# Paged history in row pairs: a DRAM copy of the written blocks, one gather for two batches, and a front in steps

## The chip, the cores and the metric

One NeuronCore of one Trainium2 chip runs the whole program; the other cores do nothing. The metric is device time in microseconds (us) of one execution, the median of several runs. PE is TensorE, DVE VectorE, ACT ScalarE, POOL GpSimd, SP SyncE.

## What is computed

Four layers, each added to its input `x` of 32 batches (B) by 32 tokens (T) by 256. The first three are small: a base product with a low-rank adapter chosen by batch, and two 32x32 token mixers whose weights are chosen by batch. The fourth is attention over a paged cache, and it is what matters here:

```python
slot = pos // BLOCK                       # pos = kv_lens + token, BLOCK = 16
off = pos % BLOCK
blk = jnp.take_along_axis(block_tables, slot, axis=1)
k_blocks = k_blocks.at[blk, :, off, :].set(k.transpose(0, 2, 1, 3))
v_blocks = v_blocks.at[blk, :, off, :].set(v.transpose(0, 2, 1, 3))
k_all = k_blocks[block_tables]...
v_all = v_blocks[block_tables]...
scores = jnp.einsum('bghtd,bgsd->bghts', qg, k_all) * SCALE
allowed = (kpos <= pos) & (kpos > pos - WINDOW)        # WINDOW = 128
o = softmax(where(allowed, scores, -inf)) @ v_all
```

The block tables are random, so batches share blocks: a batch writes its 32 new keys and values into up to three blocks, and another batch may read them as its history, or overwrite them. Of two writers of one row the last one counts. So every history row has to be looked up among the new rows, and so has every new row itself.

## The kernel before

**Layout.** 1024 tokens are 8 tiles of 128 rows, a tile being four batches. A cache row (one position, keys and values of all four groups) is 1 KB. The loop at the end goes over batches, one history of 128 rows each.

**Front, to about 60 us.** DVE looks up block numbers (L563 to L601) and makes `hist_idx`, one column of 128 row numbers for each batch. Then it finds, for 40 columns (32 of history, 8 of own tokens), which new row, if any, replaces each row: ACT squares distances to 96 written runs (`distances`, L438), POOL compares (`within`, L373), DVE picks the last writer (`find`, L639 and L642), each over 128x960 values four times; the result is `patch_idx` (L692). POOL also issues the history gathers (`gather`, L363), builds the rotation tables (L409) and adds the identity to `bd2` (L402), which the mixers need. PE runs the adapter product for all eight tiles (L858, L860; call it lora), the mixer products between them (L867, two of them), and then, tile by tile, the mixed input transposed (`mix`, L878) with keys and values (L893), and then queries (L902) with the mixed input (L910). ACT empties PSUM after each. ACT's sine (L432) and the switch to square roots (L434) lie ahead of the lora loop. DVE rotates the keys in four steps of two tiles (`rotate`, L661 to L672; semaphore `v_k`).

**Hand-over.** SP writes the new keys and values to `new_rows` in DRAM (L326). POOL, when all four writes have landed and `patch_idx` is there, runs `patch(i)` for each tile: one indirect DMA that replaces own rows in `qkv` (L378), and for each of its four batches one that replaces history rows in `hist` (L384; indices out of bounds leave the row alone). 20 gathers are issued ahead (`AHEAD`), the other 12 between the patches (`LATE`).

**Loop.** For step n, PE computes the scores of batch n (L964 mask, L966), transposes the keys of batch n+2 (`step_in`, L944, waiting for `s_patch[n+2]`) and the probabilities of batch n (L948), and multiplies values (L1005); once a group of four, it brings in queries (L921), new keys (L933, waiting for `s_own`), new probabilities (L981, L982), new values (L990) and the output product (L1022). DVE takes maxima (L743), ACT exponentials (L503) and copies (L493). Stores go out on SP (L329).

**The order** on each engine is written out by hand; each engine runs its list strictly in order, and semaphores join them. `ring` (scores' buffers) and the 40-column search share one piece of SBUF.

Of the kernel before, what the change touches and what calls it, by code (L numbers as in the profile page):

```python
# [61 lines left out]
BIAS = float(1 << 17)  # L62
# [11 lines left out]
for _name, _n in (("ident", P), ("slot", SLOTS), ("look", LOOK), ("target", 3), ("offset", NCOL),  # L74
                  ("t", 1), ("inv", HALF), ("same", P), ("pick", 4 * TILES), ("adapter", 1),
                  ("order", RUNS * B), ("key", WINDOW), ("group", P), ("t_eye", T),

                  ("q_scale", HD), ("k_scale", HD), ("scaling", 1)):
    CONST[_name] = (_at, _n)
    _at += _n  # L80
CONST_W = _at


INTS = {"lens_col": (0, NCOL), "lens_rb": (NCOL, 1), "w1_idx": (NCOL + 1, 1), "w2_idx": (NCOL + 2, 1),
        "adapter_idx": (NCOL + 3, B), "table": (NCOL + 3 + B, SLOTS)}
INTS_W = NCOL + 3 + B + SLOTS
# [4 lines left out]
def constants():  # L91
# [10 lines left out]
    put("look", np.arange(LOOK)[None])  # L102
    put("target", (p // B)[:, None] + 4 * np.arange(3)[None] - BACK)
    put("offset", np.concatenate([np.repeat(p[:, None], B, 1), np.repeat(WINDOW + p[:, None] % T, TILES, 1)], 1))
# [3 lines left out]
    rb = np.arange(4 * TILES)  # L108
    put("pick", (p[:, None] // B == rb[None] // TILES) & ((p[:, None] % B) // BT == rb[None] % TILES))
    put("adapter", (p // R)[:, None])  # L110
    i, b = np.arange(RUNS * B) // B, np.arange(RUNS * B) % B
    put("order", (T * b + BLOCK * i)[None] + BIAS - 0.5)
# [6 lines left out]
def mask_constants():  # L119

    t, key = np.arange(T)[:, None], np.arange(KEYS)[None]
    band = np.where((key > t) & (key <= t + WINDOW), 0.0, MASKED)
    sel = np.zeros((2, 32, B, G, T))
    sel[0] = np.eye(T)[:, None, None, :]
    sel[1] = np.eye(B)[:, :, None, None]

    return [(v.astype(np.float32).view(np.uint32) >> 16).astype(np.uint16) for v in (band, sel.reshape(64, B * P))]
# [11 lines left out]
def cond_resid_kernel(nc, ints, const, low, xT, WbT, W1T, W2, WqkvT, WoT, cache, band, select,  # L139
                      new_rows, w1_rows, w2_rows, out):  # L140
    with ExitStack() as ctx:
# [11 lines left out]
        low_sb = sb("low_sb", [P, LOW_W])  # L153
        lens_dyn = sb("lens_dyn", [64, 1])
        xT_sb = sb("xT_sb", [P, C, TOK])
# [4 lines left out]
        sel_sb = sb("sel_sb", [P, B, P], BF16)  # L160
# [6 lines left out]
        look_all = sb("look_all", [P, 3, P])  # L167
        look_own = sb("look_own", [P, 3, 4 * TILES])
        ones = sb("ones", [P, P])
        eps = sb("eps", [P, 1])  # L170
        inblk = sb("inblk", [P, NCOL], I32)
        place = sb("place", [P, NCOL], I32)
        slot_of = sb("slot_of", [P, NCOL], I32)
        off_of = sb("off_of", [P, NCOL], I32)
        hit = sb("hit", [P, LOOK, NCOL])
        block_of = sb("block_of", [P, NCOL])
        row_of = sb("row_of", [P, NCOL])
        hist_idx = sb("hist_idx", [P, B], I32)
        run_lo = sb("run_lo", [P, RUNS, B])
        run_hi = sb("run_hi", [P, RUNS, B])  # L180
        run_shift = sb("run_shift", [P, RUNS, B])
        run_sum = sb("run_sum", [P, RUNS * B])
        run_len = sb("run_len", [P, RUNS * B])
        run_reach = sb("run_reach", [P, RUNS * B])
        best = sb("best", [P, NCOL])
        nobody = sb("nobody", [P, NCOL])
        patch_idx = sb("patch_idx", [P, NCOL], I32)
# [16 lines left out]
        w1_sb = sb("w1_sb", [B, T * T])  # L204
        w2_sb = sb("w2_sb", [B, T * T])
        bd1 = sb("bd1", [P, TILES, P])
        bd2 = sb("bd2", [P, TILES, P])
        M_sb = sb("M_sb", [P, TILES, P])
        x1 = sb("x1", [P, TILES, D])
        x3T = sb("x3T", [P, TILES, C, P])  # L210

# [10 lines left out]
        hist = sb("hist", [P, B, 2 * KW])  # L222
        qbd = sb("qbd", [P, 2, HH * BT, G, T])
# [3 lines left out]
        rdiag = sb("rdiag", [P, 2, BT * HH, T])  # L227


        shared = sb("shared", [P, 8 * (HH * KEYS + STEP_W + T)])  # L230
        Pr = shared[:, 0:8 * HH * KEYS].rearrange("p (n h k) -> p n h k", n=8, h=HH)
        ring = shared[:, 8 * HH * KEYS:].rearrange("p (n k) -> p n k", n=8)
        above = shared[:, 0:NCOL * RUNS * B].rearrange("p (n j) -> p n j", n=NCOL)
        Pr_new = sb("Pr_new", [P, 2, HH, BT, T])
        PTbd = sb("PTbd", [P, 2, G, BT, HH, T])
        rsum_wide = sb("rsum_wide", [P, 2, BT * HH * T])
        oT = sb("oT", [P, 2, HH, BT, T])
        res = sb("res", [P, 2, D])
# [17 lines left out]
        s_new = sem("s_new")  # L256
        s_hist = [sem(f"s_hist{b}") for b in range(B)]
        s_own = [sem(f"s_own{g}") for g in range(TILES)]
        s_patch = [sem(f"s_patch{b}") for b in range(B)]
# [5 lines left out]
        g_chain, g_ang, g_rot, g_B2, g_run = map(sem, ("g_chain", "g_ang", "g_rot", "g_B2", "g_run"))  # L265
        v_look, v_ang, v_idx, v_run, v_patch, v_wb, v_zm, v_scale, v_M, v_dyn = map(sem, (
# [39 lines left out]
        def _(sp):  # L306
# [5 lines left out]
            for got, gathered, rows, wrote in ((s_w1g, w1_sb, w1_rows, s_w1d), (s_w2g, w2_sb, w2_rows, s_w2d)):  # L312
                sp.wait_ge(got, 16)
                sp.dma_start(rows, gathered[:]).then_inc(wrote, 16)
# [19 lines left out]
        def _(pool):  # L334
# [41 lines left out]
            def patch(i):  # L376
# [5 lines left out]
                for b in range(BT * i, BT * i + BT):  # L382
# [5 lines left out]
                    if b in LATE:  # L388
                        gather(AHEAD + LATE.index(b))

# [711 lines left out]
```

## Time and profile before

| | us |
|---|---|
| median of three runs | 155.7 (155.28 to 157.61) |
| span of the profiled execution | 154.2 |
| first scores (step 0) start | 73.3 |
| last scores (step 31) start | 142.9 |
| PE busy, share of span | 124.4, 81% |
| POOL busy, share of span | 100.2, 65% |

The span runs from the first to the last instruction of one profiled execution. Read it in three stretches: the front up to about 60 us, the hand-over through DRAM to 73 us, the loop to 143 us with its tail. A time such as "L964 at 73.29" is a start, counted from the start of the span. A granted clock of 1.00 is 2.4 GHz on PE, 0.50 is 1.2 GHz. In the rows, a bracket gives the idle time just before an instruction and what ended it.

### The profile page before, as it was taken

How to read it: one execution, taken by the hardware profiler on the slowest of the kernel's cores; microseconds unless marked ns; L12 is line 12 of the kernel's file. 1: busy time of each engine (PE TensorE's matmuls, PEld its weight loads, DVE VectorE, ACT ScalarE, POOL GpSimd, SP SyncE). 2: the span in 40 equal slices, each digit the busy share in tenths (PEclk: the TensorE clock that was granted, in tenths of full speed). 3: DMA queues.
4: the chain of work that ended last, by engine and by line, in shares of the span. 5: the costliest groups of instructions: out<-in, count | busy, mean ns of one | idle time of the engine just before them, and what ended most of it. 6: DMA issues, size and time to landing. Idle time of an engine off the chain costs nothing.

```text
span 154.2 us, 2812 instructions
## 1 busy us (share of the span) xinstructions
PE 124.4 (81%) x864; PEld 89.6 (58%) x864; DVE 99.8 (65%) x237; ACT 91.6 (59%) x317; POOL 100.2 (65%) x97
## 2 busy tenths in 40 slices
PE   0089589999989999903978769499969979899973
PEld 0064145457669888701957557387747757577741
DVE  0789964923927899850576776566788776556652
ACT  3003596333467878950778866827867786587920
POOL 5698289965048777777877777877777777740000
PEclk9999965555999999985579999869999999999999
DMA  5993451000001389631111212132231212200011
GB/s 166 426 306 70 66 172 34 0 0 2 0 4 47 98 181 297 233 104 37 49 43 38 52 45 70 40 88 54 62 79 36 95 48 69 80 20 34 0 40 68
DMA packets 9214, 12.92 MB, mean 84 GB/s; under 512 B 4605, under 2 KB 6801, under 8 KB 9008
## 3 DMA queue, kind: packets, MB, share of 16 engines
q0 software_dynamic: 3552, 6.12, 14.3%
q1 hardware_dynamic: 5088, 3.97, 8.6%
q10 hardware_dynamic: 560, 2.65, 5.1%
q8 instruction: 7, 0.11, 0.3%
q14 instruction: 7, 0.06, 0.1%
HBM read 13.96 MB, written 2.36 MB: 106 GB/s over the span
## 4 chain that ended last, share of the span: by engine, by line
PE 32%; POOL 30%; issue 15%; DVE 10%; DMA 10%; ACT 1%; POOLq 1%; ACTq 0%; DVEq 0%
POOL hist L384 16%; PE bank L858 8%; POOL hist L363 7%; PE bank L860 5%; PE bank L893 5%; POOL qkv L378 4%; DMA hist<-cache,hist_idx 3%; PE bank L1022 3%; DMA new_rows<-qkv 2%; DMA ints_sb<-ints 2%; PE bank L867 2%; PE bank L966 2%; PE bank L878 2%; DMA hist<-new_rows,patch_idx 2%; PE bank L1005 1%
## 5 line engine op out<-in xcount | busy, mean ns | idle before, releaser
L384 POOL DMA_INDIRECT hist<-new_rows,patch_idx x32 | 33.8, 1055 | 9.8 <-issue 9.5
L363 POOL DMA_INDIRECT hist<-cache,hist_idx x32 | 31.6, 988 | 12.3 <-issue 8.8
L503 ACT ACTIVATE shared<-bank,negmax 128x160 f32<-128x160 f32 x64 | 24.7, 390 | 16.8 <-DVE negmax L743 16.2
L743 DVE TENSOR_REDUCE negmax<-bank 128x2 f32<-128x320 f32 x32 | 15.7, 490 | 15.6 <-PE bank L966 14.7
L966 PE MATMUL bank<-shared,qbd 128*128 128x160 f32 x128 | 24.9, 321 | 0.0
L966 PEld LDWEIGHTS bank<-shared,qbd 128*128 128x128 f32 x128 | 21.4, 209 | 0.5 <-issue 0.3
L493 ACT COPY shared<-bank 128x384 f32<-128x384 f32 (+2 forms) x36 | 15.8, 442 | 7.0 <-PE bank L944 4.9
L858 PE MATMUL bank<-Wb_sb,xT_sb 128*128 128x256 f32 x32 | 13.3, 557 | 2.5 <-DVE Wb_sb L624 2.5
L944 PE MATMUL bank<-cst,hist 128*128 128x128 f32 x32 | 9.8, 307 | 6.6 <-DMA hist<-new_rows,patch_idx 6.2
L373 POOL TENSOR_TENSOR shared<-run_reach,shared 128x960 f32<-128x960 f32 x4 | 8.9, 2226 | 9.1 <-ACT shared L438 9.0
L639 DVE SCALAR_TENSOR_TENSOR shared<-shared,run_shift 128x960 f32<-128x960 f32 x4 | 9.4, 2352 | 6.9 <-POOL shared L373 6.9
L503 ACT ACTIVATION_READ_ACCUMULATOR shared<-bank,negmax 128x1 f32 x64 | 12.5, 196 | 0.0
L948 PE MATMUL bank<-cst,shared 128*128 128x128 f32 x64 | 12.3, 274 | 0.0
L858 PEld LDWEIGHTS bank<-Wb_sb,xT_sb 128*128 128x128 f32 x32 | 7.9, 272 | 7.4 <-DVE Wb_sb L624 3.4
L964 PE MATMUL bank<-maskr,sel_sb 128*128 128x320 bf16 x32 | 10.4, 326 | 1.8 <-ACT qbd L515 1.5
L438 ACT ACTIVATE shared<-run_sum,row_of 128x96 f32<-128x96 f32 x40 | 11.6, 364 | 0.0
L944 PEld LDWEIGHTS bank<-cst,hist 128*128 128x128 f32 x32 | 4.8, 151 | 9.9 <-issue 7.2
L444 ACT COPY x<-bank 128x256 f32<-128x256 f32 x8 | 3.0, 370 | 11.7 <-PE bank L860 11.7
L378 POOL DMA_INDIRECT qkv<-new_rows,patch_idx x8 | 8.2, 1026 | 2.4 <-issue 2.4
L1022 PE MATMUL bank<-Wo_sb,oT 128*128 128x256 f32 x32 | 9.7, 435 | 0.0
L1005 PE MATMUL bank<-shared,hist 128*32 128x64 f32 x256 | 9.6, 230 | 0.0
L833 PE MATMUL bank<-low_sb 128*128 128x64 f32 x8 | 2.0, 428 | 8.5 <-DMA low_sb<-low 8.5
(135 smaller groups left out, 268.0 us busy)
## 6 DMA issues: line engine op xcount, KB each, us to landing
xT_sb<-xT ACTq DMA_DIRECT2D x1, 1024.0 KB, 7.8
new_rows<-qkv SPq DMA_DIRECT2D x4, 256.0 KB, 4.0
out<-res SPq DMA_DIRECT2D x8, 128.0 KB, 1.7
low_sb<-low SPq DMA_DIRECT2D x1, 640.0 KB, 7.2
cst<-const ACTq DMA_DIRECT2D x1, 533.5 KB, 4.0
Wqkv_sb<-WqkvT ACTq DMA_DIRECT2D x1, 512.0 KB, 11.0
hist<-cache,hist_idx POOLq DMA_INDIRECT x32, 2.9
sel_sb<-select ACTq DMA_DIRECT2D x1, 512.0 KB
```

Source lines behind the costliest of these rows:

```text
L363: nc.gpsimd.indirect_dma_start(hist[:, b, :], None, cache, bass.IndirectOffsetOnAxis(ap=hist_idx[:, b:b + 1].bitcast(U32), axis=0)).then_i ...
L378: nc.gpsimd.indirect_dma_start(qkv[:, i, QW:], None, new_rows, bass.IndirectOffsetOnAxis(ap=patch_idx[:, B + i:B + i + 1].bitcast(U32), ax ...
L384: nc.gpsimd.indirect_dma_start(hist[:, b, :], None, new_rows, bass.IndirectOffsetOnAxis(ap=patch_idx[:, b:b + 1].bitcast(U32), axis=0), bo ...
L438: nc.scalar.activation(above[:, c, :], run_sum[:], ACT.Square, scale=-0.5, bias=row_of[:, c:c + 1]).then_inc(a_near, 1)
L493: nc.scalar.copy(ring[:, (m + 2) % 8, cols], step_ps[m % 2][:, cols]).then_inc(a_step, 1)
L503: nc.scalar.activation(Pr[:, n % 8, h, :], S_ps[n % 2][:, h, :], ACT.Exp, bias=negmax[:, n % 4, h:h + 1], accum_out=esum[:, g % 2, HH * j ...
L743: nc.vector.tensor_reduce(negmax[:, n % 4, :], S_ps[n % 2], AX_X, ALU.max, negate=True).then_inc(v_max, 1)
L858: nc.tensor.matmul(x1_ps[i % 3], xT_sb[:, c, rows], Wb_sb[:, c, :], start=(c == 0), stop=False)
L944: last = nc.tensor.transpose(ps[:, HH * WINDOW:], hist[:, m + 2, 0:KW], cv("ident"))
L948: last = nc.tensor.transpose(ps[:, WINDOW * h:WINDOW * h + WINDOW], Pr[:, (m - 2) % 8, h, 0:WINDOW], cv("ident"))
L966: last = nc.tensor.matmul(S_ps[n % 2][:, h, :], qbd[:, g % 2, BT * h + j, :, :].rearrange("p g t -> p (g t)"), ring[:, n % 8, HH * WINDOW: ...
L1022: last = nc.tensor.matmul(res_ps[g], oT[:, g % 2, h, :, :].rearrange("p b t -> p (b t)"), Wo_sb[:, h, :], start=(h == 0), stop=(h == HH - 1))
```

## The change

- **DRAM copy.** The 96 blocks that are written (three per batch) are read early into SBUF with one indirect DMA on POOL (96 rows of 16 KB, into space of `hist`), and SP writes them to `fresh` in DRAM (1.57 MB). New rows are scattered into that copy by POOL, one indirect DMA per tile (`scatter(i)`, after `v_k` i//2+1), a row beaten by a later writer going out of bounds. `new_rows` and SP's four writes are gone.
- **Row pairs.** `gather(m)` fetches 2 KB pairs of rows for batches 2m and 2m+1 (64 pairs each) into `pairs`: 16 gathers, all issued ahead, instead of 32. `patch(m)` replaces pairs out of `fresh`: 16 instead of 32. `own(i)` reads eight tiles as before. SP then spreads each patched pair tile into `hist`, two DMAs per pair tile, 32 in all, each released by `s_patch[m]`; the loop waits for `s_keys`.
- **Index search.** A pair belongs to one block, so history needs only the number of the written block it lies in, out of 96; own rows need the last writer (8 columns by 96). ACT and POOL have no part in it any more.
- **Front in steps.** PE and ACT run lora tile i, mix tile i-2 and new keys and values of tile i-3 in one loop; the mixers follow lora tiles 1 and 2. DVE does the whole search before the rotation angles; ACT has the sine in its step i = 3, with the square-root table behind it.
- **Odds and ends.** The memsets of `qbd` and `PTbd` move from POOL to DVE; the mask selector is loaded small (64 KB) and widened by DVE; `const` grows from 1067 to 1451 columns (533.5 to 725.5 KB); several buffers share space.

```diff
 @block.sync
+            sp.wait_ge(s_fresh_in, 16)
+            sp.dma_start(fresh.rearrange("(j r) k -> j (r k)", r=BLOCK), fresh_sb).then_inc(s_fresh, 16)
+            def keys_to_rows(m):
+                sp.wait_ge(s_patch[m], 16)
+                for h in range(2):
+                    sp.dma_start(hist[:, 2 * m + h, :],
+                                 pairs[h:P:2, m, :]).then_inc(s_keys[2 * m + h], 16)
-                sp.dma_start(new_tiles[:, 2 * j:2 * j + 2, :], qkv[:, 2 * j:2 * j + 2, QW:]).then_inc(s_new, 16)
+            for m in range(10):
+                keys_to_rows(m)
+            for i in range(3):
+                store(i)
+                keys_to_rows(10 + 2 * i)
+                keys_to_rows(11 + 2 * i)
+            for i in range(3, TILES):
+                store(i)
 @block.gpsimd
+            pool.wait_ge(v_fresh, 1)
+            nc.gpsimd.indirect_dma_start(
+                fresh_sb, None, cache.rearrange("(n r) k -> n (r k)", r=BLOCK),
+                bass.IndirectOffsetOnAxis(ap=fresh_of[:].bitcast(U32), axis=0)).then_inc(s_fresh_in, 16)
             pool.wait_ge(v_idx, 1)
-            for b in range(BT):
-                gather(b)
-            within(0)
+            for m in range(5):
+                gather(m)
             pool.wait_ge(s_bd2, 16 * BT)
             nc.gpsimd.tensor_tensor(bd2[:], bd2[:], free(cv("ident"), (0, TILES), (1, P)), ALU.add).then_inc(g_B2, 1)
-            within(1)
+            for m in range(5, PAIRS):
+                gather(m)
 ...
-            within(2)
-            within(3)
-            for b in range(BT, AHEAD):
-                gather(b)
-            pool.wait_ge(v_patch, 1)
-            pool.wait_ge(s_new, 16 * (TILES // 2))
+            pool.wait_ge(v_patch, 3)
+            pool.wait_ge(s_fresh, 16)
             for i in range(TILES):
-                patch(i)
+                scatter(i)
+            pool.wait_ge(s_new, 16 * TILES)
+            for i in range(TILES):
+                patch(2 * i)
+                own(i)
+                patch(2 * i + 1)
 @block.scalar
+            for i in range(TILES + 3):
                 if i < TILES:
+                    x1_out(i)
+                if 2 <= i < TILES + 2:
+                    x3T_out(i - 2)
+                if i == 3:
+                    act.wait_ge(v_ang, 1)
+                    nc.scalar.activation(cossin[:], ang[:], ACT.Sin).then_inc(a_sin, 1)
+                    act.wait_ge(v_look, 1)
+                    nc.scalar.activation(unread[:], eps[:], ACT.Sqrt)
+                if i >= 3:
+                    kv_out(i - 3)
+                if i in (6, 8, 10):
+                    k_root((i - 6) // 2)
 @block.vector
+            link(nc.vector.tensor_tensor(meets, free(run_mid[:], (0, TILES), (1, NRUN)),
+                                         free(own_row[:], (1, TILES), (0, NRUN)), ALU.subtract))
+            link(nc.vector.tensor_tensor(meets, meets, meets, ALU.mult))
+            link(nc.vector.tensor_tensor(meets, meets, free(run_reach[:], (0, TILES), (1, NRUN)), ALU.is_lt))
+            dve.wait_ge(p_M, 1)
+            nc.vector.tensor_tensor(M_sb[:, 0:4, :], M_ps[0], bd2[:, 0:4, :], ALU.add).then_inc(v_M, 1)
+            link(nc.vector.tensor_tensor(meets, meets, free(cv("order"), (0, TILES), (1, NRUN)), ALU.mult))
+            link(nc.vector.tensor_reduce(best[:], meets, AX_X, ALU.max))
 ...
+            nc.vector.tensor_copy(sel_sb[:].rearrange("p b (g t) -> p b g t", g=G),
+                                  free(sel_t[:], (T, B), (0, G), (1, T))).then_inc(v_dyn, 1)
 @block.tensor
+            for i in range(TILES + 3):
+                if i < TILES:
+                    lora(i)
+                if i in (1, 2):
+                    mixer(i - 1)
+                if i == 1:
+                    pe.wait_ge(v_at, 1)
+                    spread(pair_at_ps, fresh_pair)
+                    nc.tensor.matmul(own_at_ps, cv("same"), fresh_own[:], start=True, stop=True).then_inc(p_at, 1)
+                if 2 <= i < TILES + 2:
+                    mix(i - 2)
+                if i >= 3:
+                    new_kv(i - 3)
 ...
-                    pe.wait_ge(s_patch[m + 2], 16)
+                    pe.wait_ge(s_keys[m + 2], 16)
```

## Rows read from the trace of the kernel before

**Rows 1.** Timeline of POOL: start, duration, engine, line, operation; first and last patch issue.
```profile
67.78 1.02 POOL L378 DMA_INDIRECT qkv<-new_rows,patch_idx  x1 [0.30 <-issue]
...
135.95 1.01 POOL L384 DMA_INDIRECT hist<-new_rows,patch_idx  x1 [0.31 <-issue]
```

**Rows 2.** Timeline of PE in the loop: scores of steps 0, 13, 17 and 31.
```profile
73.29 0.43 PE L964 MATMUL bank<-maskr,sel_sb 128*128 128x320 bf16 x1
...
103.27 0.31 PE L964 MATMUL bank<-maskr,sel_sb 128*128 128x320 bf16 x1
...
111.33 0.31 PE L964 MATMUL bank<-maskr,sel_sb 128*128 128x320 bf16 x1
...
142.85 0.31 PE L964 MATMUL bank<-maskr,sel_sb 128*128 128x320 bf16 x1
```

**Rows 3.** Windows: length, then busy us and count of PE, PEld, DVE, ACT, POOL, clock, DMA.
```profile
8.00:20.00 12.00, 9.07 (x24) 4.88 (x24) 11.01 (x29) 4.50 (x9) 8.42 (x9) 1.00 0.55 135
20.00:36.00 16.00, 15.99 (x34) 8.83 (x35) 8.30 (x5) 9.01 (x34) 12.70 (x10) 0.52 0.16 47
...
74.00:84.00 10.00, 8.51 (x47) 7.29 (x46) 7.34 (x18) 7.82 (x30) 7.87 (x8) 0.76 0.19 49
...
104.00:114.00 10.00, 9.92 (x110) 7.41 (x108) 7.36 (x20) 7.38 (x29) 7.55 (x9) 1.00 0.25 71
```

**Rows 4.** Timeline of PE: first products, lora tile 0, first new keys.
```profile
8.45 1.97 PE L833 MATMUL bank<-low_sb 128*128 128x64 f32 x8 [8.45 <-DMA low_sb<-low]
...
20.01 1.34 PE L858 MATMUL bank<-Wb_sb,xT_sb 128*128 128x256 f32 x4 [2.48 <-DVE Wb_sb L624]
...
70.59 0.48 PE L933 MATMUL bank<-cst,qkv 128*128 128x128 f32 x1 [4.81 <-DMA qkv<-new_rows,patch_idx]
```

**Rows 5.** The chain that ended last, PE in the front: start, length, line.
```profile
25.64 2.00 PE bank L858 x4
27.64 1.15 PE bank L860 x2
...
39.03 1.09 PE bank L867 x8
40.12 0.87 PE bank L858 x4
40.99 0.63 PE bank L860 x2
...
47.26 0.44 PE bank L878 x4
...
52.95 1.95 PE bank L893 x8
```

**Rows 6.** Timeline of DVE in the front: angles, a small operation, the search, last key rotation.
```profile
9.45 1.90 DVE L584 TENSOR_SCALAR turns<-turns 128x256 f32<-128x256 f32 x1 [0.51 <-POOL turns L358]
11.39 1.34 DVE L587 SCALAR_TENSOR_TENSOR ang<-turns,ang 128x256 f32<-128x256 f32 x3
...
17.31 0.20 DVE L599 SCALAR_TENSOR_TENSOR row_of<-block_of,off_of 128x40 f32<-128x40 f32 x1
...
25.20 5.49 DVE L639 SCALAR_TENSOR_TENSOR shared<-shared,run_shift 128x960 f32<-128x960 f32 x1 [3.50 <-POOL shared L373]
...
41.19 1.15 DVE L639 SCALAR_TENSOR_TENSOR shared<-shared,run_shift 128x960 f32<-128x960 f32 x1
...
59.81 0.28 DVE L672 TENSOR_TENSOR qkv<-same,cross 128x128 f32<-128x128 f32 x1
```

**Rows 7.** Timeline of ACT: the sine and the table load behind it.
```profile
15.79 0.42 ACT L432 ACTIVATE cossin<-ang 128x256 f32<-128x256 f32 x1
16.23 1.28 ACT L434 ACT_TABLE_LOAD   x1
```

**Rows 8.** DMA: issues (count, size, us to landing); queue 1 (packets, MB, share).
```profile
hist<-new_rows,patch_idx POOLq DMA_INDIRECT x32, 2.5
w_rows<-w_sb SPq DMA_DIRECT2D x2, 128.0 KB, 1.9
...
q1 hardware_dynamic: 5088, 3.97, 8.6%
```

More of the change, by code:

```diff
@@ L119, in mask_constants @@
 def mask_constants():
[L121 to L127, printed above, removed]
+    row, key = np.arange(2 * T)[:, None], np.arange(KEYS)[None]
+    band = np.where((row > T) | ((key >= row) & (key < row + WINDOW)), 0.0, MASKED)
+    sel = np.repeat(np.eye(B)[:, :, None], T, 2).reshape(B, B * T)
+    return [(v.astype(np.float32).view(np.uint32) >> 16).astype(np.uint16) for v in (band, sel)]
 def free(ap, *dims):
@@ L313, in _ @@
                 sp.wait_ge(got, 16)
-                sp.dma_start(rows, gathered[:]).then_inc(wrote, 16)
+                sp.dma_start(rows, gathered).then_inc(wrote, 16)
             sp.wait_ge(z_bd, 2)
@@ new lines, in _ @@
+            nc.vector.scalar_tensor_tensor(out=pair_idx[:], in0=stepped[:], scalar=float(BLOCK // 2), in1=half_off[:],
+                                           op0=ALU.mult, op1=ALU.add).then_inc(v_idx, 1)
+            dve.wait_ge(s_wb, 16)
+            for c in range(C):
+                w = Wb_sb[:, c, P * c:P * c + P]
+                nc.vector.tensor_tensor(w, w, cv("ident"), ALU.add).then_inc(v_wb, 1)
+            link(nc.vector.tensor_scalar(mask0[:], iv("adapter_idx", slice(0, ER)), cv("adapter", slice(0, ER)),
+                                         cv("scaling", slice(0, ER)), ALU.is_equal, ALU.mult))
@@ new lines, in _ @@
+            for m in range(3):
+                last = nc.vector.scalar_tensor_tensor(out=same_block[:, m, :], in0=run_ps, scalar=looked[:, m:m + 1],
+                                                      in1=cv("weight"), op0=ALU.is_equal, op1=ALU.mult)
+            link(last)
+            link(nc.vector.tensor_reduce(fresh_at[:], same_block, AX_X, ALU.max))
+            nc.vector.tensor_tensor(fresh_pair[:], free(cv("pick_pair"), (0, 3), (1, PAIRS)),
+                                    free(fresh_at[:], (1, 3), (0, PAIRS)), ALU.mult)
@@ L645, in _ @@
[L645 to L650 removed]
+            link(nc.vector.tensor_tensor(sel_t[0:2 * T, :, :], free(cv("later", slice(0, 2 * T)), (0, B), (1, T)),
+                                    free(odd_all[0:2 * T, :], (1, B), (0, T)), ALU.is_equal))
@@ L653, in rotate @@
+            nc.vector.tensor_scalar(maskr[rows, 0:WINDOW], cv("key", rows), lens_dyn[rows, 0:1], MASKED,
+                                    ALU.is_lt, ALU.mult).then_inc(v_dyn, 1)
             def rotate(w, heads, j, steps=range(4)):
@@ L828, in _, with spread @@
         def _(pe):
+            def spread(ps, wide):
+                for i in range(2):
+                    chunks = range(2 + i)
+                    for m in chunks:
+                        at = SHIFTS + BLOCK * i - 4 * BLOCK * m
+                        last = nc.tensor.matmul(ps[i], cv("spread")[:, at:at + P], wide[:, m, :],
+                                                start=(m == 0), stop=(m == chunks[-1]))
+                return last
+            pe.wait_ge(v_look, 1)
+            spread(pair_ps, look_pair)
+            nc.tensor.matmul(own_ps, cv("same"), look_own[:], start=True, stop=True)
+            nc.tensor.matmul(run_ps, ones[:], look_run[:], start=True, stop=True).then_inc(p_look, 1)
             pe.wait_ge(s_low, 16)
```

473 lines of the change are left out of this document (246 added, 227 removed).

## Prediction

> **What bounds the kernel now.** I read the page's chain first, then POOL's timeline, then PE's in the loop, then windows for the clock, and last DVE and ACT in the front.
>
> In the loop, POOL hands out the histories. From its first to its last patch issue it does 52 issues (8 own, 32 patches, 12 late gathers) in 68.2 us, 1.34 us each [rows 1]. Steps 0 to 31 of the scores take 69.6 us, 2.24 us a step [rows 2], hardly more than POOL's list. PE is close behind: from step 13 to step 17, where nothing waits, four steps take 8.06 us, 2.02 each [rows 2], and the window around them has PE busy 9.92 of 10 us at the full clock [rows 3]. So the loop is POOL's by a tenth only; PE is the next bound.
>
> Before the loop, scores start at 73.29 although the last key rotation ends at 60.1 [rows 2, 6]: the rest is the way through DRAM and POOL's list. Before that, PE sets the pace, and much of it at the low clock: from 20 to 36 us it is busy all the time with a granted clock of 0.52 [rows 3], after standing idle for 2.48 us until 20.01 [rows 4]. At the low clock a lora tile costs 2.00 + 1.15 = 3.15 us, at the full one 0.87 + 0.63 = 1.5 us [rows 5].
>
> **Loop.** After the change POOL has 24 issues left for 32 batches: 24 x 1.34 = 32 us, half of PE's time, and it has them ahead. A 2 KB pair has as many descriptors as a 1 KB row; bounds: the 1.34 us of rows 1, or, if an issue is paid by the byte, twice that (a rival below). SP adds 32 spreads, well under one per step. So the loop falls to PE's pace: 31 x 2.02 = 62.5 instead of 69.6, a gain of 7.1. Below: 0, if the page's other waits take over; above: a little more, since the first steps lack value products. On SP, spreads 10 to 15 stand behind stores 0 to 2 (steps 11, 15, 19), and are first needed at step 18: no wait. The tail from 142.85 to 154.2, 11.4 us, stays.
>
> **Front, up to lora.** DVE's first lookup waits for `const`; its 192 KB more cost about 1 us, and the two memsets put before it on DVE hide behind that load (if the cover goes: about 2 us each). The lookup products now come first on PE: 14 records. Small records cost there 1.97 / 8 = 0.25 each [rows 4], so 3.5 us, from about 8.0 to 11.5. PE's other products before lora are the 9.07 us that it was busy from 8 to 20 [rows 3] less about 2 for the old lookups: 7.1, which ends at 18.6. DVE has `pair_idx` at about 12.5 (some 25 small operations at 0.20 [rows 6]), adds the identity to the base weights once they are there (about 14, later than before by the 1.57 MB block read, 1 to 2 us), and so lora starts at 18.6 without the 2.48 us of idleness. I take it at the full clock. Two lora tiles, 3.0; mixer 0, 1.1; six index products, 1.5; lora, mixer 1, mix: 3.0; two steps of lora, mix and keys at 1.5 + 0.44 + 0.95 = 2.9 [rows 5]; one more lora and mix, 1.9: PE stands at 35.0, waiting for `x3T` tile 2.
>
> **What it waits for.** ACT is in its step i = 3, where the sine waits for `v_ang`, and DVE now makes the angles last. Behind that wait stand ACT's copies of keys, x1 and x3T, and for these waits PE. From 19.4 (after the second `zm`): 17 small operations, 3.4; five on 768 values, 0.93 each by 1.15 for 960 [rows 6], 4.7; two additions to `M_sb`, 1.4; 13 small, 2.6; about 1 lost to POOL's addition of the identity. That is 32.5. The angles were 1.34 + three scalar operations, two of them near 1.9 beside POOL's memsets [rows 6]; without those near 0.35 as other operations of that size: 2.5 in all, bounds 2.3 and 5.6. `v_ang` at 35.0. Then sine 0.42, table load 1.28 [rows 7], the dummy root 0.2, keys, x1 and x3T copies 1.3: PE goes on at 38.2, after 3.2 us idle.
>
> Here the clock is the question. In this trace idle times of 2.48 and 4.81 us [rows 4] were followed by low stretches (20 to 36 at 0.52; 74 to 84 still 0.76 [rows 3]), so 3.2 us will be too. And the first of them lasted through five whole lora tiles and ended in the mixers. I take the two remaining steps with lora as low: (3.15 + 0.9 + 1.9) x 2 = 11.9 instead of 5.8. The rest is 0.95 + 2 x 1.4 + 0.95 = 4.7 at the full clock. Keys done: 38.2 + 4.7 + 5.8 = 48.7 at the full clock, 54.8 with the low stretch; before, 54.9 [rows 5].
>
> The Trainium skill (TensorE: Matmul & The Clock Gate, Part 1) says that the throttled clock is the default and sustained matmul work releases it. In this trace PE was fully busy for 16 us and stayed low [rows 3], so I don't rely on it; by that rule the low stretch would be short, and the time near the second case below.
>
> **Hand-over.** `v_k` of the last two tiles came 5.2 us after the last keys (54.9 to 60.1 [rows 5, 6]); I keep that: 60.0. DVE's widening of the mask selector (4096 values, at most 4.9 us at the rate of L639 [rows 6]) lies between the angles and the rotation, beside POOL's gathers and rotation tables, which end near 41 (12.5, 16 x 1.34, the addition and the tables), before keys of tile 1 are out at the earliest; without that cover it would cost its length. POOL waits for `s_new` with only patches and own rows behind it. Two scatters remain, 1.34 each; the last is issued at 61.4 and lands 2.5 later as patches do [rows 8]: 63.9. Patch 0 lands 2.5 later, 66.4. New is the spread: 0.5 for the second issue, and 1.9 as for the 128 KB of `w_rows` [rows 8] (bounds 1.5 and 4): 68.8. Scores 0 at 69.1 instead of 73.3, a gain of 4.2. Own rows (one issue behind patch 0) land at 67.7, and the query loop (8 x 1.35) ends at 65.6: both hidden.
>
> The Trainium skill (GPSIMD Engine Reference, Specifications) says that POOL and DVE share SBUF interfaces and collide where DVE reads two SBUF inputs. The trace agrees: L639 took 5.49 us beside POOL's arithmetic and 1.15 alone [rows 6]. By that rule the search would lose the whole 2.4 us or so of POOL's addition, not 1, and the time would be about 1 us more.
>
> **Sum.** 154.2 - 4.2 - 7.1 = 142.9 span; the runs' median lies 1.5 above the span: **144.4**. Its own range is 139 to 149.
>
> **Rivals.**
> - *The clock stays up* (PE reaches the gate late, or recovers at once): scores 0 at 63.0, 10.3 earlier; span 136.8, time **138**. For it: the mixers now come early, and the low stretch ended in them; against: both idle times here led to low stretches.
> - *The front eats the gain*: the clock stays low through the query loop (keys 10.5 us later than at the full clock, 59.2, queries 8 x 2.7 = 21.6 on, 81; scores 0 at 82.5, 9.2 late), or DVE's five search operations and angles collide as L639 did: 5.49 instead of 1.15 twice and angles at 5.6 make 12 us more. Span up to 156, time **150 to 157**. For it: everything from the search on hangs on one DVE list, and `v_ang` stands at its end; each us there is a us at the end.
> - *POOL pays by the byte*: 2.7 us a gather. 16 of them and the addition end near 58, the tables at 62, key rotation (before, four times 2.4) at 72, scatters and the way as above put scores 0 at 82; time about **156**. Against: nothing in the rows speaks of bytes.
> - *The spread is the bound, slower*: if the copy from every second partition goes in 128-byte pieces. Queue 1 took 8.6% of 16 engines for 5088 packets [rows 8], 0.042 us each; 1024 pieces on 16 engines are 2.7 us a batch, longer than PE's 2.02. The loop takes 31 x 2.7 = 83.7: time 69.1 + 83.7 + 11.4 + 1.5 = **166**. It decides from 2.45 us a batch on. Against: both sides have runs of 1 KB or more.
>
> **Chances.** Forecast 0.42; clock up 0.27; front eats it 0.18, about half of that below 152; by the byte 0.06; spread or anything else that is slower 0.07. The range 136 to 154 holds the first two and most of the third. Two per cent, 3.1 us, is about what a measurement of this kernel can tell from no change; below 152.6 is faster: 0.42 + 0.27 + 0.11 = 0.80. Slower (above 158.8): 0.07, the spread. Same: 0.13.
>
> **What would show it.** Loop: scores a steady 2.0 us apart, PE busy over 95%, no wait of L944's successor for a DMA; wrong if steps stay above 2.2. Gate: an ACT wait for the last angle operation, and right after it PE idle 2 to 4 us; wrong if `v_ang` comes before 30 or after 40. Clock: near 0.5 somewhere between 38 and 52; wrong if it is 1.00 there. Hand-over: scores 0 about 9 us after the last key rotation. Spread: landing near 2 us. The forecast falls most easily by the length of DVE's list before `v_ang`.

## The result, and the profile after

The changed kernel takes **151.16 us** (median of 4 runs, 150.91 to 151.36) beside 155.71 for the kernel before: a ratio of 0.971 (95% interval 0.968 to 0.975), faster by 4.5 us. The forecast was 144.4 with a range of its own of 139 to 149, so the direction was right and most of the expected 11.3 us are missing. The profiled execution has a span of 149.2, 5.0 less than the 154.2 of before.

One number of the kernel before is needed for the experiments on the clock: of 28 executions beside them, 3 had a mean granted clock of 0.954 to 0.977 and took 149.7 to 150.1 us, and the 25 others had 0.88 to 0.92 (0.90 in the profiled execution above) and took 155.2 to 159.6.

**The loop gained what was forecast.** Timeline of PE after, scores of steps 0, 13, 17 and 31 (start, duration, line, operation):

```profile
76.23 0.42 PE L1079 MATMUL bank<-maskr,sel_sb 96*128 96x320 bf16 x1
...
101.72 0.31 PE L1079 MATMUL bank<-maskr,sel_sb 96*128 96x320 bf16 x1
...
109.78 0.31 PE L1079 MATMUL bank<-maskr,sel_sb 96*128 96x320 bf16 x1
...
137.84 0.31 PE L1079 MATMUL bank<-maskr,sel_sb 96*128 96x320 bf16 x1
```

Against [rows 2], steps 0 to 31 take 61.6 us and not 69.6: 1.99 a step, 8.0 us gained (forecast 7.1). Steps 13 to 17 take 8.06 in both. POOL has its list done at 99.86 instead of 135.95 [rows 1]. The tail is 11.4 us in both.

**The front and the hand-over lost.** Scores start at 76.23 and not at 73.29 [rows 2]: 2.9 later, where 4.2 earlier was forecast. So 8.0 gained less 2.9 lost make the 5.0 between the spans (2.94 and 7.95 before rounding). The loss begins at mixer 0. Timeline of PE after (in brackets: idle before, and what ended it), then the chain that ended there (start, length, what):

```profile
20.77 1.13 PE L957 MATMUL bank<-Wb_sb,front 128*128 128x256 f32 x4
21.83 0.70 PE L959 MATMUL bank<-C_sb,zm 64*128 64x256 f32 x2
27.97 2.08 PE L967 MATMUL bank<-bd 128*128 128x128 f32 x8 [5.45 <-DMA bd<-w_rows]
```

```profile
6.90 6.61 DMA probs<-W,ints_sb
...
13.53 7.72 DMA w_rows<-probs
...
25.06 2.87 DMA bd<-w_rows
```

Two lora tiles end at 22.5 (forecast 21.6) and then PE stands idle for 5.45 us: the small transfers that build the mixers' operands (`w_sb` to `w_rows` in DRAM, from there into `bd1` and `bd2`) are late. `w_rows` takes 7.7 us in the chain. The DMA view of 0 to 30 us (issues, KB each, median us to landing) has its company:

```profile
w_rows<-probs SPq DMA_DIRECT2D x2, 128.0 KB, 7.9
bd<-w_rows SPq DMA_DIRECT2D x8, 32.0 KB, 2.5
...
pairs<-cache,pair_idx POOLq DMA_INDIRECT x7, 7.2
...
hist<-cache,fresh_of POOLq DMA_INDIRECT x1, 12.4
```

`w_rows` took 1.9 before the change [rows 8]. The last line is the new block read, 96 rows of 16 KB, issued at 8.08. And after the wait comes the low clock. Windows of after (busy us of PE, PEld, DVE, ACT, POOL, then clock and DMA share):

```profile
20.00:24.00 4.00, 2.52 (x9) 1.27 (x8) 3.79 (x19) 0.74 (x2) 0.00 (x0) 1.00 0.96 342
24.00:28.00 4.00, 0.03 (x1) 0.03 (x1) 0.84 (x1) 0.00 (x0) 2.66 (x2) 0.82 0.57 94
28.00:40.00 12.00, 12.00 (x43) 9.69 (x43) 4.86 (x16) 0.74 (x2) 9.26 (x10) 0.50 0.92 315
40.00:44.00 4.00, 4.00 (x19) 2.85 (x19) 3.75 (x12) 2.87 (x5) 1.35 (x3) 0.97 0.63 185
44.00:68.00 24.00, 24.00 (x118) 19.61 (x116) 15.79 (x41) 17.82 (x55) 11.87 (x12) 1.00 0.11 39
```

PE is busy throughout 28 to 40 us at 1.2 GHz, and at 2.4 GHz again from about 40 on. Lora before the wait ran at the full clock (1.00 from 20 to 24 us).

**The hand-over** is as long as before: 13.1 us from the last key rotation (63.14) to scores 0, where 9 was forecast. Timeline of POOL after; six of eight scatters go out in one row behind `v_k(2)`:

```profile
56.83 1.00 POOL L427 DMA_INDIRECT fresh_rows<-qkv,new_idx  x1 [0.30 <-issue]
59.64 1.13 POOL L427 DMA_INDIRECT fresh_rows<-qkv,new_idx  x1 [1.82 <-DVE qkv L770]
...
66.37 1.02 POOL L427 DMA_INDIRECT fresh_rows<-qkv,new_idx  x1 [0.30 <-issue]
69.62 1.05 POOL L434 DMA_INDIRECT pairs<-fresh_rows,patch_idx  x1 [2.23 <-DMA fresh_rows<-qkv,new_idx]
...
99.86 1.00 POOL L434 DMA_INDIRECT pairs<-fresh_rows,patch_idx  x1 [0.31 <-issue]
```

### The profile page after: what moved, and what is told of

Same layout as the page of the kernel before. It is cut to its first block, busy times and chain, and to the rows that moved or that the text cites. A ratio compares the mean times of both kernels' runs of the same rounds, so it can differ in the third digit from the quotient of the medians.

```text
span 149.2 us, 2825 instructions
## 1 busy us (share of the span) xinstructions
PE 121.7 (82%) x886; PEld 91.9 (62%) x886; DVE 95.2 (64%) x270; ACT 81.0 (54%) x277; POOL 61.0 (41%) x66
## 4 chain that ended last, share of the span: by engine, by line
PE 54%; DMA 20%; ACT 8%; issue 7%; POOL 4%; DVE 3%; SPq 2%; POOLq 0%; ACTq 0%
PE bank L1082 10%; DMA w_rows<-probs 5%; PE bank L957 5%; PE bank L1079 5%; DMA probs<-W,ints_sb 4%; PE bank L1138 4%; PE bank L1121 4%; PE bank L1063 4%; PE bank L993 3%; DMA ints_sb<-ints 3%; PE bank L979 3%; PE bank L959 3%; PE bank L967 3%; POOL fresh_rows L427 2%; PE bank L1106 2%
## 5 line engine op out<-in xcount | busy, mean ns | idle before, releaser
L555 ACT ACTIVATE probs<-bank,negmax 128x160 f32<-128x160 f32 x64 | 24.6, 389 | 11.2 <-DVE negmax L829 10.2
L1082 PE MATMUL bank<-front,qbd 128*128 128x160 f32 x128 | 24.0, 312 | 0.0
L1082 PEld LDWEIGHTS bank<-front,qbd 128*128 128x128 f32 x128 | 20.7, 203 | 0.1
L434 POOL DMA_INDIRECT pairs<-fresh_rows,patch_idx x16 | 16.0, 1002 | 6.8 <-issue 4.6
L545 ACT COPY front<-bank 128x384 f32<-128x384 f32 (+2 forms) x36 | 15.8, 441 | 5.0 <-PE bank L1059 4.8
L420 POOL DMA_INDIRECT pairs<-cache,pair_idx x16 | 15.6, 972 | 6.0 <-issue 4.3
L1079 PE MATMUL bank<-maskr,sel_sb 96*128 96x320 bf16 x32 | 10.3, 321 | 3.6 <-ACT qbd L567 3.2
L555 ACT ACTIVATION_READ_ACCUMULATOR probs<-bank,negmax 128x1 f32 x64 | 12.6, 196 | 0.0
L1063 PE MATMUL bank<-cst,probs 128*128 128x128 f32 x64 | 12.3, 274 | 0.0
L957 PE MATMUL bank<-Wb_sb,front 128*128 128x256 f32 x32 | 10.3, 454 | 0.0
## 6 DMA issues: line engine op xcount, KB each, us to landing
cst<-const ACTq DMA_DIRECT2D x1, 725.5 KB, 5.0
```

The lines of the kernel that those rows point to most:

```text
L420: nc.gpsimd.indirect_dma_start(pairs[:, m, :], None, cache.rearrange("(n r) k -> n (r k)", r=2), bass.IndirectOffsetOnAxis(ap=pair_idx[:, ...
L434: nc.gpsimd.indirect_dma_start(pairs[:, m, :], None, fresh.rearrange("(n r) k -> n (r k)", r=2), bass.IndirectOffsetOnAxis(ap=patch_idx[:, ...
L545: nc.scalar.copy(ring[:, (m + 2) % 8, cols], step_ps[m % 2][:, cols]).then_inc(a_step, 1)
L555: nc.scalar.activation(Pr[:, n % 8, h, :], S_ps[n % 2][:, h, :], ACT.Exp, bias=negmax[:, n % 4, h:h + 1], accum_out=esum[:, g % 2, HH * j ...
L957: nc.tensor.matmul(x1_ps[i % 2], xT_sb[:, c, rows], Wb_sb[:, c, :], start=(c == 0), stop=False)
L1063: last = nc.tensor.transpose(ps[:, WINDOW * h:WINDOW * h + WINDOW], Pr[:, (m - 2) % 8, h, 0:WINDOW], cv("ident"))
```

## The experiments

Theory A: the block read delays `w_rows` and so the mixers. Rival B: the five early pair gathers do. Theory C: the low clock behind the wait is a cost of its own. Theory D: the order of the key operations in ACT's and DVE's lists holds the scatters back; rival E: the landings alone count. On the loop, the forecast's own theory (POOL's list set it) has F as its rival (bytes or the smaller mask product did). Times are medians of four runs, to be set against 151.2 (151.0 when the changed kernel was run again).

**Block read moved behind the addition to bd2.** In POOL's list:

```diff
-            pool.wait_ge(v_fresh, 1)
-            nc.gpsimd.indirect_dma_start(
-                fresh_sb, None, cache.rearrange("(n r) k -> n (r k)", r=BLOCK),
-                bass.IndirectOffsetOnAxis(ap=fresh_of[:].bitcast(U32), axis=0)).then_inc(s_fresh_in, 16)
...
             nc.gpsimd.tensor_tensor(bd2[:], bd2[:], free(cv("ident"), (0, TILES), (1, P)), ALU.add).then_inc(g_B2, 1)
+            pool.wait_ge(v_fresh, 1)
+            nc.gpsimd.indirect_dma_start(
+                fresh_sb, None, cache.rearrange("(n r) k -> n (r k)", r=BLOCK),
+                bass.IndirectOffsetOnAxis(ap=fresh_of[:].bitcast(U32), axis=0)).then_inc(s_fresh_in, 16)
```

> GpSimd's gather of the whole fresh blocks (96 rows of 16 KB) is issued after its addition of the identity into bd2 instead of ahead of the angles. Theory A (the block read fills the DMA engines just as the small w_rows and bd transfers need them): w_rows lands about 2 us after its issue, as before the change (1.9), not 7.9; mixer 0 starts by 23 and not at 27.97, PE waits there 1 us at most, and the time is 144 to 147 us. Rival B (the five early pair gathers, 256 KB each, do it): w_rows still takes 6 to 8 us and the time stays at 150 to 152. Rival C (the wait itself is cheap, and its cost is the half clock behind it): the wait goes as in A, and what is gained is larger or smaller than 5 us by what the granted clock then does from 24 to 40 us.

Measured: **142.4 us** (141.95 to 144.22), 8.8 less than the changed kernel. Rows of its DMA view, of PE's timeline and its windows:

```profile
w_rows<-probs SPq DMA_DIRECT2D x2, 128.0 KB, 1.9
bd<-w_rows SPq DMA_DIRECT2D x8, 32.0 KB, 3.7
```

```profile
23.06 1.13 PE L967 MATMUL bank<-bd 128*128 128x128 f32 x8 [0.16 <-POOL bd L445]
...
38.29 1.13 PE L993 MATMUL bank<-Wqkv_sb,x3T 128*128 128x256 f32 x4 [1.38 <-ACT x3T L491]
...
67.38 0.42 PE L1079 MATMUL bank<-maskr,sel_sb 96*128 96x320 bf16 x1
```

```profile
28.00:40.00 12.00, 10.62 (x51) 7.74 (x50) 10.18 (x33) 7.04 (x17) 9.54 (x10) 1.00 1.00 335
```

`w_rows` is back at 1.9, mixer 0 starts 4.9 earlier, and scores 0 come 8.85 earlier, so the wait is not all of it: the clock stays at 1.00. A holds, B falls as the main cause, and C is spoken for. The changed kernel issues the block read 4.5 us ahead of `w_rows` (8.08 and 12.55) and the first pair gather 0.2 us behind it (12.80); whether its lead, its bytes or its 16 KB rows make the read the one that matters, no run separates.

**The five early pair gathers moved instead, the block read left.**

```diff
-            for m in range(5):
-                gather(m)
             pool.wait_ge(s_bd2, 16 * BT)
...
-            for m in range(5, PAIRS):
+            for m in range(PAIRS):
                 gather(m)
```

> The block read stays where the change put it; the first five pair gathers are issued behind the addition of the identity into bd2 instead of ahead of it. Theory A: w_rows still takes 6 us or more, mixer 0 still starts after 26, the time is 150 to 152. Rival B: w_rows near 2 us, mixer 0 by 23, the time 145 to 148.

Measured: 151.2, as the changed kernel; `w_rows` still takes 6.8, mixer 0 starts at 27.67 after 4.67 idle (DMA view, then PE's timeline). As A has it.

```profile
w_rows<-probs SPq DMA_DIRECT2D x2, 128.0 KB, 6.8
```

```profile
27.67 2.05 PE L965 MATMUL bank<-bd 128*128 128x128 f32 x8 [4.67 <-POOL bd L447]
```

**Both moved.** The two diffs together.

> The block read and the first five pair gathers are both issued behind the addition of the identity into bd2. Theory A: as with the block read alone moved, 144 to 147 us, within 1 us of it. Rival B: as with the gathers alone moved. If each alone leaves w_rows slow and only both together bring it to 2 us, the cause is the sum of the bytes in flight and neither part alone.

Measured: 147.25, not within 1 us of the first. The mixers are as early (23.28, `w_rows` and `bd` 1.9 each), but on POOL the block read and all 16 gathers now stand between the addition to `bd2` and the rotation tables, which end at 47.57. DVE's key list waits 9.60 us for the tables, ACT's first key root 5.78 for DVE, and PE for the copies behind that root (PE's timeline):

```profile
48.94 2.08 PE L991 MATMUL bank<-Wqkv_sb,x3T 128*128 128x256 f32 x4 [3.98 <-ACT x3T L489]
```

From 48 to 52 us the clock is 0.58. A second wait took the place of the one removed, and the clock with it. `bd` at 1.9 here and 3.7 with the gathers early says that B is a small part of the truth.

**PE kept busy through the wait**, nothing else changed:

```diff
                 if h == 0:
+                    for _ in range(9):
+                        nc.tensor.matmul(bank[7][:, 0:256], xT_sb[:, 0, 0:P], Wb_sb[:, 0, :], start=True, stop=True)
                     pe.wait_ge(s_bd1, 16 * BT)
```

> Everything stays late, but TensorE multiplies on through its 5.45 us wait ahead of mixer 0: nine extra matmuls of 128x128 by 256 columns f32, whose result nobody reads. Theory A alone (the wait is the cost): mixer 0 still at 28, time 150.5 to 152. Rival C (the half clock after the wait is the cost): the granted clock stays at 1.00 behind 28 us, TensorE's work from 28 to 40 us shortens, the keys are done 4 us or more earlier, and the time is 145 to 148. If the clock falls all the same, the fall has another cause than this wait, and the time stays at 151.

Measured: **145.9** (145.37 to 149.4), although `w_rows` takes 7.8 and mixer 0 starts at 28.33:

```profile
28.33 1.13 PE L969 MATMUL bank<-bd 128*128 128x128 f32 x8 [0.63 <-POOL bd L449]
```

```profile
28.00:40.00 12.00, 11.67 (x68) 9.33 (x69) 8.71 (x29) 4.47 (x7) 9.42 (x10) 1.00 0.91 309
```

(PE's timeline, then its window.) The eight mixer records take 1.13 us instead of 2.08. The clock alone is worth 5.3 us, the lateness of the operands the remaining 3.5 of the 8.8.

**The same in the kernel before**, which has 2.48 us of idleness ahead of the first lora tile [rows 4]:

```diff
+            for _ in range(5):
+                nc.tensor.matmul(bank[7][:, 0:256], xT_sb[:, 0, 0:P], xT_sb[:, 0, 0:256], start=True, stop=True)
             pe.wait_ge(v_wb, C)
             pe.wait_ge(a_C, 1)
```

> The kernel before the change, with TensorE multiplying through its 2.48 us of idleness ahead of the first lora tile: five extra matmuls of 128x128 by 256 columns f32, whose result nobody reads. Theory C (the half clock behind a wait is a cost of its own, in the kernel before too): the granted clock from 20 to 36 us is 1.00 and not 0.52, the keys are done 4 to 6 us earlier, and the time is 149 to 151, what the kernel before takes in the executions whose mean granted clock is 0.965 or more. Rival: the clock falls all the same, 155 to 157.

Measured: **148.8** (148.53 to 150.28), less than the changed kernel takes. Windows and scores 0 and 31:

```profile
20.00:28.00 8.00, 8.00 (x32) 4.93 (x30) 4.47 (x6) 7.74 (x30) 7.37 (x6) 1.00 0.29 92
28.00:40.00 12.00, 11.57 (x62) 8.44 (x61) 10.04 (x8) 6.84 (x24) 11.64 (x7) 1.00 0.01 2
```

```profile
66.52 0.43 PE L966 MATMUL bank<-maskr,sel_sb 128*128 128x320 bf16 x1
...
135.63 0.31 PE L966 MATMUL bank<-maskr,sel_sb 128*128 128x320 bf16 x1
```

C holds: the 0.52 of [rows 3] cost about 7 us (8 against the kernel before on the same chip, 157.2). The three executions of the kernel before with a mean clock above 0.95, 149.7 to 150.1 us, say the same without extra products. At the full clock the comparison reads 148.8 before, 145.9 after, 142.4 with the read late; the loop still takes 69.1 in the first (66.52 to 135.63) and 62.1 in the last.

**POOL's list in the loop made longer**, by 56 fills of a spare tile between patches and own rows:

```diff
+            def pad():
+                for _ in range(2):
+                    link(nc.gpsimd.memset(spare[:], 0.0))
+
             for i in range(TILES):
                 patch(2 * i)
+                pad()
                 own(i)
+                pad()
                 patch(2 * i + 1)
+                for _ in range(1 + i % 2):
+                    pad()
```

> The changed kernel with GpSimd's list in the loop made as long again as before the change: behind its 24 patches and own rows it fills a spare tile 56 times (128x640 f32, near 0.6 us each by the 0.95 us of the 128x1024 fills at the start), some 35 us, and no transfer is added. If the loop was set by the time that GpSimd needs for its list, as predicted, the scores fall back from 1.99 to 2.15 to 2.3 us a step, the last patch is issued near 137, and the time is 155 to 160. Rival F (the loop gained by something else, fewer bytes to move or the scores over 96 rows): 1.99 a step and 151 to 152.5.

Measured: 165.1, more than the 155 to 160 expected, because the list came out longer (POOL's first and last patch, then a group by line, and scores 0 and 31):

```profile
68.61 1.05 POOL L435 DMA_INDIRECT pairs<-fresh_rows,patch_idx  x1 [2.23 <-DMA fresh_rows<-qkv,new_idx]
...
140.91 1.01 POOL L435 DMA_INDIRECT pairs<-fresh_rows,patch_idx  x1 [0.77 <-POOL spare L468]
```

```profile
L468 POOL MEMSET spare<- 128x640 f32 x56 | 35.9, 641 | 1.9
```

```profile
75.71 0.43 PE L1088 MATMUL bank<-maskr,sel_sb 96*128 96x320 bf16 x1 [0.19 <-ACT front L554]
...
151.00 0.31 PE L1088 MATMUL bank<-maskr,sel_sb 96*128 96x320 bf16 x1
```

72.3 us of list, 75.3 us of loop, 2.43 a step, with the same transfers. So with the fewer bytes and the smaller mask product of the changed kernel a long list alone brings a long loop back, and steps 13 to 17, where nothing waits, cost the same 8.06 before and after: F falls. That POOL's list set the loop before the change follows by analogy, from 68.2 us of list and 69.6 of loop there.

**Key roots one step earlier on ACT.**

```diff
-                if i in (6, 8, 10):
-                    k_root((i - 6) // 2)
+                if i in (5, 7, 9):
+                    k_root((5, 7, 9).index(i))
```

> The changed kernel with ACT's key roots k_root(0 to 2) one step earlier in its list (i = 5, 7, 9 and not 6, 8, 10). Theory D (the hand-over is 13 us and not 9 in part because the rotations wait for ACT's root, DVE's waits of 4.2 and 2.0 us, so that six scatters stand behind v_k(2) on GpSimd): rotations of the first tile pairs end 2 us earlier, the last scatter is issued near 64.5 and not 66.37, scores 0 near 74.4, time 149 to 150. Rival E (the longer landings alone make the hand-over, and the scatters are behind nothing): last scatter within 0.5 us of 66.4, time 150.5 to 152.

Measured: 151.2, no change; the last scatter goes out at 66.32. The waits of after show DVE 6.2 us behind ACT's root (L502). With the root early, DVE waits just as long at the same place for something else (DVE's timeline):

```profile
52.31 0.42 DVE L777 TENSOR_REDUCE ssum<-sq 128x8 f32<-128x256 f32 x1 [4.13 <-ACT sq L498]
```

DVE's list has `k_sums(j + 1)`, which wants the squares of the next two tiles, ahead of `rotate(j)`. The row had named the later of two waits; the other was hidden behind it.

**Roots early, and rotate ahead of the next sums.**

```diff
+                rotate(1, G, j).then_inc(v_k, 1)
                 if j + 1 < TILES // 2:
                     k_sums(j + 1)
-                rotate(1, G, j).then_inc(v_k, 1)
```

> The changed kernel with the key roots one step earlier on ACT, and with VectorE's list mended too: it rotates a tile pair before it waits for the squares of the next pair (k_sums(j + 1) behind rotate(j), not ahead of it). The run with the roots alone showed why they gave nothing: VectorE then waited 4.13 us for ACT's squares of tile 3 instead of for the root. Theory D (the order of VectorE's key list holds the rotations back, and through them six scatters): v_k(1) near 51.5 and not 54.6, the last scatter near 64 and not 66.4, scores 0 near 74, time 148.5 to 149.7. Rival E (the last keys, or the landings, set the hand-over): 150.5 to 152.

Measured: 149.2 (148.12 to 149.74), last scatter at 64.68 (POOL's timeline), scores 0 at 74.76 (PE's; 76.23 in the changed kernel).

```profile
64.68 0.97 POOL L427 DMA_INDIRECT fresh_rows<-qkv,new_idx  x1 [0.30 <-issue]
```

```profile
74.76 0.43 PE L1079 MATMUL bank<-maskr,sel_sb 96*128 96x320 bf16 x1
```

D holds, with 1.7 of the 2.4 us expected of the last scatter; the order is worth 1.5 to 2 us, not the 4 that the hand-over was too long by.

**On top of the late read.** Three steps towards a better kernel: roots early; with rotation tables behind gather 12 as well; with PE kept busy (ten products, as above) ahead of the first own keys too.

> The block read late as in the run with only that, and the key roots one step earlier. Theory D: with the front early, GpSimd's rotation tables (they end at 42.25 in that run) come after the first keys, so the earlier root must wait on ACT for them, about 2 us, with the copies of x1 and x3T behind it; the gain is small, 0 to 1 us: 141.5 to 143. Rival E: no change at all, 142.4.

> As the run before it, and GpSimd makes the four rotation tables behind gather 12 and not behind gather 15. Theory D: the tables end near 39.5, v_k(1) comes near 43, the last scatter is issued near 55 and not 57.52, and the time is 139.5 to 140.5. Rival E: 142 to 143.

> As the run before it, and TensorE multiplies through its wait of 5 us ahead of the first own keys: ten extra matmuls of 128x128 by 256 columns f32, whose result nobody reads. Theory C, as it stands after the run with the filled gap (the half clock that follows a wait costs as much as the wait): the granted clock in the first 9 us of the loop is 1.00 and not 0.50, the first four steps go at about 2 us, and the time is 2 to 3 us below the run before it: 137 to 138.5. Rival: these steps wait for POOL's patches and the spreads, not for TensorE, and the time stays within 0.7 us of the run before it.

Measured: 143.6, 142.8 and 144.6 (143.0 to 145.1, 141.6 to 144.3, 141.9 to 147.0). No gain over 142.4. The first two still have DVE's order just shown: in the second DVE waits 2.39 and 1.99 us for ACT's squares. The third kept PE at work before the loop, but it then waited 0.71, 0.28, 1.32 and 1.39 us for own rows and spreads, and from 72 to 76 us the clock was 0.50 all the same, so the start of the loop hangs on the transfers. Its 144.6 is no price of that, though: its profiled execution also had 1.40 us of idleness ahead of mixer 0, 0.88 in the run before it, and a clock of 0.50 from 28 to 32 us, where that run had 1.00.

```profile
24.20 1.13 PE L969 MATMUL bank<-bd 128*128 128x128 f32 x8 [1.40 <-POOL bd L445]
```

**Late read, tables, roots and rotate together.**

> Block read late, rotation tables behind gather 12, roots early, and rotate ahead of the next sums. Theory D: v_k(1) near 43.5, scatters from 44.4 on, the last near 55 and not 57.5, scores 0 near 65, time 139 to 141. Rival E: 142 to 143, as without the last step.

Measured: 140.1 to 147.9 with mean clocks of 0.975 to 0.918, median 145.3. The profiled execution (142.9) has an idleness of 1.83 us ahead of mixer 0, and a lora tile just behind it at the half clock (PE's timeline):

```profile
23.95 1.16 PE L969 MATMUL bank<-bd 128*128 128x128 f32 x8 [1.83 <-DMA bd<-w_rows]
...
26.61 2.05 PE L959 MATMUL bank<-Wb_sb,front 128*128 128x256 f32 x4
```

**The same with four products in that gap; the same without any, but with the early gathers also behind bd2** (tables behind gather 9, four gathers between and behind the scatters); **and the changed kernel again**, on one chip.

> The kernel with the block read late, rotation tables behind gather 12, roots early and rotate ahead of the next sums, and four extra matmuls of 128x128 by 256 columns f32 (read by nobody) ahead of mixer 0. If the half clock behind the 1.8 us of idleness there made that kernel scatter from 140 to 148 us: granted clock 1.00 from 24 to 60 us in the profile, all executions between 138.5 and 141.5, mean clock above 0.96. If something else did: the same scatter.

> The same moves without extra matmuls; instead the early pair gathers also go behind the addition of the identity into bd2 (bd then lands in 1.9 and not 3.7 us, as in the run with both late), the tables come behind gather 9, and the last four gathers between and behind the scatters. No idleness of TensorE ahead of mixer 0 above 0.5 us, granted clock 1.00 to 60 us, first patch near 59.5, time 138.5 to 141 in all executions. If the clock or the list of GpSimd holds it back all the same: 142 to 148.

> The changed kernel once more, on the same chip as the two before it: 150.5 to 152, with TensorE's wait of 5.45 us ahead of mixer 0 and a clock of 0.50 behind it. The runs with the filled gap and the late read are then to be set against 151 and not against another chip's number.

Measured: **140.2** (139.55 to 141.81), 141.6 (141.11 to 142.28) and 151.0 (150.23 to 151.53), beside 156.5 for the kernel before. Windows of the first:

```profile
20.00:28.00 8.00, 8.00 (x43) 6.10 (x43) 7.43 (x21) 0.74 (x2) 6.29 (x5) 1.00 0.77 194
28.00:40.00 12.00, 12.00 (x61) 8.68 (x60) 11.26 (x33) 6.82 (x16) 9.50 (x9) 1.00 1.01 328
40.00:60.00 20.00, 20.00 (x97) 16.25 (x95) 13.68 (x37) 14.24 (x46) 12.17 (x14) 1.00 0.35 115
60.00:76.00 16.00, 9.34 (x41) 7.48 (x41) 8.04 (x18) 9.08 (x32) 12.39 (x12) 0.68 0.54 165
```

The four products pull all executions to within 2.3 us (the slowest is 0.3 above the bound expected) and take 5 off the median; the best executions with and without them are alike (139.6 and 140.1). The second does it without extra work, by removing the idleness (PE is busy throughout 20 to 28 us, at 1.00), and is 1.4 slower (0.6 above its expected bound). Both beat both kernels, by 9 us and more.

## Why the prediction was right and wrong

The span came out 6.3 us longer than the 142.9 of the sum. The last key rotation ends 3.1 late (63.14 for 60.0), the hand-over takes 4.0 more (13.1 for 9.1), and the loop 0.9 less; the tail is as forecast. The other 0.5 is the margin between span and time. So two steps failed, mixer 0 and the hand-over.

- **Loop: right, size and mechanism.** 8.0 gained for 7.1. 24 issues from 69.62 to 99.86 are 1.31 each with 2 KB pairs, so POOL does not pay by the byte. Spreads land in 3.0 us each (1.9 forecast), but in the loop they are hidden: neither the rival by the byte nor that of the slow spread came.
- **Front up to lora: right.** Lookup products end at 11.4, `pair_idx` comes at 12.5, lora starts at 19.08 (18.6 forecast) at the full clock.
- **Mixer 0: this step failed first.** "two lora tiles, 3.0; mixer 0, 1.1" has no wait in it. I had charged the 1.57 MB block read with 1 to 2 us of lateness for the base weights, and with nothing for the other transfer in flight beside it: `w_rows`, which I priced at 1.9 elsewhere from [rows 8], a row taken where no such read ran. It cost 5.45 us of idleness. None of my rivals had this mechanism; the one that ends at 150 to 157 met the number, by other ways (DVE's collisions, the clock at the queries).
- **The clock: right that idleness would bring it, wrong place.** It was low from 28 to 40, not from 38 to 50, because the idleness came at the mixers. I forecast 6.1 us for it (54.8 - 48.7); the filled gap gives 5.3. The sum of the front was off by the wait, not by the price of the clock. The keys are done at 57.96, 3.2 after the forecast and not 5.45, mainly because the 3.2 us of idleness that I had put at the gate did not come as well.
- **The gate (ACT's sine, waiting for `v_ang`): wrong in the changed kernel, right with the read late.** In the changed kernel `v_ang` comes at 42.4 for 35.0, outside the 30 to 40 that I had given, because DVE waited 5.31 and 4.68 us for the two mixers; PE reaches step 3 late and is never idle there (last angle operation, DVE's timeline):

```profile
42.08 0.29 DVE L732 TENSOR_SCALAR ang<-ang 128x256 f32<-128x256 f32 x1
```

With the read late, `v_ang` comes at 35.1 (35.0 forecast), the keys are done at 49.1 (48.7 forecast at the full clock), PE idles 1.38 and not 3.2, and the clock stays: this is my rival of the clock that stays up, up to here. That `v_ang` fits so well is in part luck: the list started 0.8 late (20.2 for 19.4) and lost 2.0 and not 1 to POOL's addition, and the small operations, priced at 0.20 each, took about 2 us less in all.

- **Hand-over: the second step that failed, a term mis-sized by 4 us** (13.1 for 9.1; in the run with the late read 13.1). From the last rotation to the last scatter 3.2 us for 1.4: not two scatters but six stood behind `v_k(2)`, as DVE's order makes two rotations wait (shown above, 1.5 of it). From that scatter to patch 0 3.25 for 2.5: it lands 2.46 after its start, as forecast, and patch 0 starts 0.79 behind the landing, which I had put at nothing. From patch 0 to scores 0 6.6 for 5.2: patch 0 lands in 2.8 and not 2.5 and the spreads of its pair in 2.4 and not 1.9; why was not tried, and this part stays open. With this term, my 138 for the clock that stays up would have been 142, which is what the late read gave.
- **POOL and DVE.** The Trainium skill (SBUF — State Buffer, Terms) says that of these two the loser of a shared port pair blocks fully. In the changed kernel POOL's addition met nothing of DVE, since DVE waited for mixer 0. With the read late it did (timelines of POOL and DVE):

```profile
20.57 2.34 POOL L445 TENSOR_TENSOR bd<-bd,cst 128x1024 f32<-128x1024 f32 x1 [1.48 <-DMA bd<-w_rows]
```

```profile
20.73 2.22 DVE L680 CAST odd_all<-place 128x32 f32<-128x32 int32 x1
```

A cast of 32 columns, 0.18 us in the changed kernel, lasts to the end of the addition. It reads one input, where I had spoken of operations with two. The trace agrees with the rule, and 2.0 us, not my 1, is what this cover costs.

- **Two rivals' times were added up low.** By the prediction's own terms, scores 0 at 82 (by the byte) makes 157 and not 156, and scores 0 at 82.5 (the front eats the gain) makes 158 and not 157. Nothing else rests on them.

## What to carry to other kernels

Price a transfer by what is in flight beside it: a large read issued for later use can stand in front of a small one that everything waits for, and here moving it behind that one cost nothing. A wait of the matrix engine has two prices, the wait and the slower clock after it; the second can be larger than the first (here 5.3 us beside 3.5), and it can be tested by itself with a few products that nobody reads. Before a wait is credited to the one releaser that a row names, look for the next thing that the waiting instruction would need.

## What was not expected of the hardware

- 2.48 us of idleness in a kernel of 155 us cost about 7 us through the clock: five products of 128x128 by 256 columns take the kernel before to 148.8. In the changed kernel the clock stood at 1.2 GHz for about 12 us of uninterrupted work, in the kernel before for 16 [rows 3]. The Trainium skill (TensorE: Matmul & The Clock Gate, Part 1) has throttling as the default that sustained work releases; both traces agree that it was released while PE worked, and I was right not to count on an early release.
- Idle times as short as 1.40 and 1.83 us ahead of mixer 0 were followed by half the clock, one of 1.38 at 38.29 and one of 0.88 ahead of mixer 0 were not. The two kernels with the first two of these gaps scattered from 140.1 to 147.9 us; with the gap filled or removed the spread was 2.3 and 1.2 us. One profile does not say which kind a kernel is.
- A 128 KB transfer took 7.9 us instead of 1.9 beside a read of 1.57 MB, and 6.8 with the pair gathers out of the way.
